# Four slots of expert 0 computed inside the drain of a decoder layer's attention part

### Which function is being tuned?

```python
x = layernorm(x + retention(x, past_kv, W_qkv, gn_weight, gn_bias))     # 32 sequences, 128 tokens, 256 channels, 16 heads
x = layernorm(x + cross_attention(x, ctx_1024, Wq, Wk, Wv, Wo, bo))      # causal, 16 heads
# mixture of experts: 8 experts, hidden size 1024, the two best experts of each token
probs = softmax(xf @ router_w.T)
topk_probs, topk_idx = top_k(probs, 2)
topk_probs = topk_probs / sum(topk_probs)
combine = zeros((N, E)).at[arange(N)[:, None], topk_idx].add(topk_probs)
h = gelu_new(einsum('nc,ech->neh', xf, w_fc) + b_fc)
out = einsum('neh,ehc->nec', h, w_proj) + b_proj
x = layernorm(x + einsum('nec,ne->nc', out, combine))
```

### What does the change do?

- Of expert 0's rows, those of the first 27 sequences fill four early slots at the head of DRAM's row buffer, padded ahead; SyncE loads the first of them in the last attention step.
- The drain is written out by hand on each engine. Slot 0 of the expert part starts behind the last sequence's attention values, and the rest of that sequence's stages run beside slots 0 and 1, as does the table of counts.
- The weights of expert 0 are split one piece a step in steps 21 to 28, those of expert 1 are loaded three steps earlier than before.
- The two halves of the output share one PSUM bank; turned rows go into the bank of `ps_prep`.
- The exponential of the gap between the two best scores moves from ScalarE to a power operation on GpSimd.
- The experts are written out one by one. Each engine loads the eight slot counts into registers once, TensorE beside the third early slot, VectorE and ScalarE beside the fourth, and the number of slots before an expert is a sum of registers.

```diff
-SPLIT = B - 4
-SPLITS = 2
-DRAIN = 4
+SPLIT = B - 11
+SPLITS = 1
 START_IDLE = 9
 DRAIN_IDLE = 3
-CHANGE_IDLE = 64
+EARLY = 4
+EARLY_SEQ = 27
+MOST = 2 * N_TOK // SLOT + E + EARLY
 BITS = 10 * P + 2 * TW
+SMALL = 2 * P + 33
...
+        ps_xs = ps_prep
+        ps_out = [bank_g[:, half * C:(half + 1) * C] for half in range(HALVES)]
...
+        def count(eng, e):
+
+            return eng.value_load(tab_i[0:1, 0, e:e + 1], min_val=1, max_val=N_TOK // SLOT)
+
+        def experts(body, slots):
+
+            g = EARLY
+            for e in range(E):
+                body(e, e % 2, slots[e], g, e + 1 < E, e + 2 < E)
+                g = g + slots[e]
 
...
+            def early_rows(g):
+
+                if g:
+                    sp.wait_ge(s["rows_turned"], g + EVER)
+                    sp.wait_ge(s["meta_ready"], g + EVER)
+                    apart(sp)
+                sp.dma_start(rows[:, :, :],
+                             sent_flat[g * SLOT:(g + 1) * SLOT, :].rearrange("(h p) c -> p h c", p=P))\
+                    .then_inc(s_rows, 16)
+
             def step(k):
                 if k >= 0:
                     run(load, At(k + 3))
+                if k == B - 1:
+                    for r in range(4):
+                        sp.wait_ge(s_sent[r], 32 * len(range(r, EARLY_SEQ, 4)))
+                    early_rows(0)
                 run(store_total, At(k - 3))
+                if k == 0:
+                    for g in range(EARLY):
+                        sp.dma_start(sent_flat[g * SLOT:(g + 1) * SLOT, :].rearrange("(h p) c -> p h c", p=P),
+                                     pad_row).then_inc(s["early_padded"], 16)
+                if k == B:
+                    early_rows(1)
+                if k == B + 1:
+                    early_rows(2)
+                if k == B + 2:
+                    early_rows(3)
...
-                if k == B + 1:
-                    pe.wait_ge(s["v_out"], B)
-                if k > B:
-                    step_drained(k)
-                    return
...
-            idle(CHANGE_IDLE)
-            pe.wait_ge(s["chain_first"], 1)
-            pe.sem_inc(s["rows_turned"], EVER)
-            turn_rows(0)
-
...
+            def proj(g, j, whi, wlo):
+                if j == 0:
+                    pe.wait_ge(s["y_biased"], HALVES * g + EVER)
+                pe.wait_ge(s["h_split"], HC * g + j + 1 + EVER)
+                at = NCH * H + j * C
+                for half in range(HALVES):
+                    cols = slice(half * P, (half + 1) * P)
+                    for n, (v, w) in enumerate(((h_hi, whi), (h_lo, whi), (h_hi, wlo))):
+                        last = mm(ps_out[half], v[j % 4][:, cols], w[:, at:at + C],
+                                  start=(j == 0 and n == 0 and half == 0), stop=(j == HC - 1 and n == 2 and half == HALVES - 1))
+                last.then_inc(s["y_done"], 1)
+
+            def slot(g, par, beside=None):
+                pe.wait_ge(s["xs_ready"], g + 1)
+                for j in range(HC + 3):
+                    if j < HC:
+                        fc(g, j, w_hi[par], w_lo[par])
+                    if j >= 3:
+                        proj(g, j - 3, w_hi[par], w_lo[par])
+                    if j == 5:
+                        turn_rows(g + 1)
+                    if beside:
+                        beside(j)
+
+            def rank_out(j):
+
+                if j == 0:
+                    logits(At(B - 2))
+                if j == 1:
+                    o_turn(At(B - 1))
+                if j == 3:
+                    att_back(At(B - 1))
+                if j == 4:
+                    att_proj(At(B - 1))
+                    rank(At(B - 2))
+                if j == 8:
+                    x2_turn(At(B - 1))
+                if j == 10:
+                    logits(At(B - 1))
+
+            def rank_last(j):
+
+                if j == 3:
+                    rank(At(B - 1))
+
+            def drain():
+
+                idle(DRAIN_IDLE)
+                att_back(At(B - 3))
+                x1_turn(At(B - 1))
+                idle(DRAIN_IDLE)
+                att_proj(At(B - 3))
+                qx(At(B - 1))
+                att_scores(At(B - 2))
+                rank(At(B - 4))
+                x2_turn(At(B - 3))
+                max_scores(At(B - 1))
+                logits(At(B - 3))
+                pe.sem_inc(s["rows_turned"], EVER)
+                turn_rows(0)
+                att_values(At(B - 2))
+                max_turn(At(B - 1))
+                pe.wait_ge(s["qx_out"], B)
+                idle(DRAIN_IDLE, to=bank_g)
+                o_turn(At(B - 2))
+                idle(DRAIN_IDLE, to=bank_g)
+                att_back(At(B - 2))
+                idle(DRAIN_IDLE, to=bank_g)
+                att_proj(At(B - 2))
+                att_scores(At(B - 1))
+                rank(At(B - 3))
+                idle(DRAIN_IDLE, to=bank_g)
+                x2_turn(At(B - 2))
+                idle(DRAIN_IDLE, to=bank_g)
+                att_values(At(B - 1))
+
+            steps(step, between)
+            pe.wait_ge(s["v_out"], B)
+            drain()
+            pe.wait_ge(s["w_ready"], HC)
+            pe.wait_ge(s["att_exp"], 4 * B)
+            slot(0, 0, rank_out)
+            slot(1, 0, rank_last)
+            slots = []
+
+            def count_next(j):
+
+                if j == 3:
+                    pe.wait_ge(s["tab_ready"], 1)
+                if j >= 3:
+                    slots.append(count(pe, j - 3))
+
+            slot(2, 0, count_next)
+            for g in range(3, EARLY):
+                slot(g, 0)
+
+            def expert(e, par, n_slots, before, has_next, has_after):
...
+            def copies_last(j):
+
+                if j == 3:
+                    att_back_out(At(B - 1))
+                if j == 6:
+                    x2_T_out(At(B - 1))
+                    x2_again(At(B - 1))
+
...
+            act.wait_ge(s["got_small"], 16)
+            steps(step, between)
+            drain()
+            act.wait_ge(s["consts_expert"], 16 * CONSTS_EXPERT)
+            act.sem_inc(s["h_done"], EVER)
+            slot(0, 0, None, copies_last)
+            for g in range(1, EARLY - 1):
+                slot(g, 0)
+            act.wait_ge(s["tab_ready"], 1)
+            slots = []
+            slot(EARLY - 1, 0, None, lambda j: slots.append(count(act, j)))
+
...
+                if c.n == EARLY_SEQ - 1:
+                    V.tensor_scalar(filled[:, 0:1], filled[:, 0:1], float(EARLY * SLOT), None, ALU.max)

...
+            def last_norms(j):
+
+                if j == 0:
+                    lg_out(At(B - 2))
+                if j == 1:
+                    att_norm(At(B - 1))
+                if j == 2:
+                    pick(At(B - 2))
+                if j == 4:
+                    ln2_stats(At(B - 1))
+                    put(At(B - 2))
+                if j == 5:
+                    ln2_norm(At(B - 1))
+
+            def last_places(j):
+
+                if j == 0:
+                    lg_out(At(B - 1))
+                    pick(At(B - 1))
+                if j == 2:
+                    put(At(B - 1))
+                if j == 3:
+                    table()
+
...
+            steps(step)
+            drain()
+            dve.wait_ge(s["consts_expert"], 16 * CONSTS_EXPERT)
+            slot(0, 0, None, last_norms)
+            slot(1, 0, None, last_places)
+            for g in range(2, EARLY - 1):
+                slot(g, 0)
+            dve.wait_ge(s["tab_ready"], 1)
+            slots = []
+            slot(EARLY - 1, 0, None, lambda j: slots.append(count(dve, j)))
+
...
+                ch.link(G.tensor_tensor(gap_e[:, :], base_e, gap[:, :], ALU.pow))
...
+            def drain():
+
+                rstd(At(B - 3), l2rstd[:, :], l2var[:, :], "ln2_var", "ln2_rstd")
+                shares(At(B - 4))
+                send(At(B - 4))
+                shares(At(B - 3))
+                rstd(At(B - 2), l2rstd[:, :], l2var[:, :], "ln2_var", "ln2_rstd")
+                send(At(B - 3))
+                shares(At(B - 2))
+                rstd(At(B - 1), l2rstd[:, :], l2var[:, :], "ln2_var", "ln2_rstd")
+                send(At(B - 2))
+                for r in range(4):
+                    pool.wait_ge(s_total[r], 16 * len(range(r, EARLY_SEQ, 4)))
+                add(0, 0)
+                shares(At(B - 1))
+                send(At(B - 1))
+                add(1, 0)
+                pool.wait_ge(s["tab_ready"], 1)
+                slots.extend(count(pool, e) for e in range(E))
+                for g in range(2, EARLY):
+                    add(g, 0)
+
```

More of the change, by code:

```diff
@@ L103, in decoder_kernel @@
         w_lo0 = sb("w_lo0", [P, WROW], f32r)
+        rows = sb("rows", [P, HALVES, ROW])
+        meta_next = sb("meta_next", [P, HALVES, 2])
+        meta = sb("meta", [P, HALVES, 2])
+        meta_i = sb("meta_i", [P, HALVES], u32)
+        h_f = [sb(f"h_f{i}", [P, SLOT]) for i in range(2)]
```

(156 more changed lines are left out.)

199 lines of the change are left out of this document (42 added, 157 removed).

### Where does the old version spend its time?

How to read it: one execution, slowest core, us unless ns; L and a number is a source line. 1 busy time by engine, 2 the same in 40 slices (tenths; PEclk the granted TensorE clock), 3 DMA queues, 4 the chain that set the end, 5 groups by cost and what they waited for, 6 DMA issues and landing times.

```text
span 1060.7 us, 31797 instructions
## 1 busy us (share of the span) xinstructions
PE 979.8 (92%) x11554; PEld 876.7 (83%) x11560; DVE 641.8 (61%) x1951; ACT 588.5 (55%) x1565; POOL 359.1 (34%) x599
## 2 busy tenths in 40 slices
PE   6999999999999999999887999999999999999960
PEld 4778888888888888888654999999999899999960
DVE  3467676676776676767743645565464655564436
ACT  3455555555655555556531656565565665565534
POOL 1124443444444444444433122222323222223223
PEclk9899999999999999999999999999999999999985
DMA  6001231111111111110032144422525342522227
GB/s 235 32 24 50 87 137 52 62 42 51 62 37 57 47 47 63 41 37 33 16 120 76 32 95 84 120 49 41 138 40 137 84 86 40 129 43 48 45 36 316
DMA packets 55831, 78.73 MB, mean 74 GB/s; under 512 B 5616, under 2 KB 44784, under 8 KB 55472
## 3 DMA queue, kind: packets, MB, share of 16 engines
q1 hardware_dynamic: 39984, 57.45, 16.9%
q0 software_dynamic: 13536, 18.16, 9.9%
q10 hardware_dynamic: 2208, 1.73, 0.6%
HBM read 51.04 MB, written 28.66 MB: 75 GB/s over the span
## 4 chain that ended last, share of the span: by engine, by line
PE 66%; DVE 15%; issue 6%; ACT 4%; POOL 4%; DMA 3%; ACTq 1%; DVEq 0%; POOLq 0%; SPq 0%
PE bank L699 17%; PE bank L710 16%; DVE row_max L945 7%; PE bank L437 5%; PE bank L552 3%; PE bank L452 3%; PE bank L427 3%; PE bank L597 3%; PE bank L505 3%; PE bank L477 3%; ACT h_f L909 2%; PE bank L583 2%; PE bank L472 2%; POOL grstd L1238 2%; DVE x_pre L976 1%
## 5 line engine op out<-in xcount | busy, mean ns | idle before, releaser
L903 ACT ACTIVATE h_hi<-bank,bfc_s 128x256 fp32r<-128x256 f32 x288 | 140.1, 487 | 175.0 <-PE bank L699 171.0
L1306 POOL DMA_INDIRECT residual_sum<-y_w,meta_i x72 | 117.6, 1634 | 340.9 <-DVE y_w L1182 330.0
L1158 DVE TENSOR_TENSOR h_lo<-h_f,h_hi 128x256 fp32r<-128x256 f32 x288 | 122.6, 426 | 176.6 <-ACT h_f L909 156.9
L699 PE MATMUL bank<-xs_hi,w_hi 128*128 128x256 f32 x576 | 166.4, 289 | 16.5 <-DVE xs_lo L1140 9.4
L699 PE MATMUL bank<-xs_lo,w_hi 128*128 128x256 f32 x576 | 162.7, 282 | 0.0
L710 PE MATMUL bank<-w_hi,h_lo 128*128 128x256 f32 x576 | 162.6, 282 | 0.0
L710 PE MATMUL bank<-w_hi,h_hi 128*128 128x256 f32 x576 | 162.5, 282 | 0.0
L699 PE MATMUL bank<-xs_hi,w_lo 128*128 128x256 f32 x576 | 161.2, 280 | 0.0
L710 PE MATMUL bank<-w_lo,h_hi 128*128 128x256 f32 x576 | 161.0, 280 | 0.0
L909 ACT ACTIVATE h_f<-bank,bfc_s 128x256 f32<-128x256 f32 x288 | 140.1, 487 | 0.0
L699 PEld LDWEIGHTS bank<-xs_hi,w_hi 128*128 128x128 f32 x576 | 108.4, 188 | 19.5 <-issue 19.5
(11 more groups left out here) (170 smaller groups left out, 1985.1 us busy)
## 6 DMA issues: line engine op xcount, KB each, us to landing
rows<-sent_rows SPq DMA_DIRECT2D x37, 258.0 KB
xcT<-in_turned SPq DMA_DIRECT2D x32, 256.0 KB, 2.9
w_raw<-in_w_fc SPq DMA_DIRECT2D x8, 1024.0 KB
w_raw<-in_w_proj SPq DMA_DIRECT2D x8, 1024.0 KB
x_t<-in_x SPq DMA_DIRECT2D x32, 128.0 KB, 2.7
residual_sum<-x_row SPq DMA_DIRECT2D x32, 128.0 KB, 1.8
last_in<-residual_sum SPq DMA_DIRECT2D x8, 512.0 KB, 7.5
result<-last_out SPq DMA_DIRECT2D x8, 512.0 KB, 2.7
```

Source lines behind the costliest of these rows:

```text
L699: last = mm(ps_h[j % 4][:, 0:SLOT], w[:, at:at + P], v[:, k, :], start=(n == 0), stop=(n == 3 * NCH - 1))
L903: A(h_hi[j % 4][:, :], ps_h[j % 4][:, 0:SLOT], ACT.Gelu_apprx_tanh, bias=bias)
L1158: V.tensor_tensor(h_lo[j % 4][:, :], h_f[j % 2][:, :], h_hi[j % 4][:, :].bitcast(f32), ALU.subtract).then_inc(s["h_split"], 1)
L1306: G.indirect_dma_start(total, bass.IndirectOffsetOnAxis(meta_i[:, half:half + 1], 0), y_w[:, half, :], None, compute_op=ALU.add)\
```

### What were the times without the change?

| | |
|---|---|
| Time, median of 3 runs | 1063.76 us (1062.62 to 1063.82) |
| Profiled execution, own time | 1062.52 us |
| Its span | 1060.7 us, granted clock 0.979 |
| PE busy | 979.8 us (92%) |
| DVE / ACT / POOL busy | 641.8 / 588.5 / 359.1 us |
| 0 to 520 us | attention steps; PE busy 69.00 of 70 us between 400 and 470 us |
| 520 to 540 us | PE busy 15.75 us, granted clock 0.83 |
| 540 to 560 us | PE busy 15.81 us, granted clock 1.00 |
| 640 to 1000 us | expert slots; PE busy 346.34 us with 2,898 matmuls (96 and 4 transposes a slot), granted clock 1.00 |
| 1040 to 1061 us | last norms; PE idle |
| Matmuls of one kind in the expert part | x576, 16 a slot, so 36 slots |

### What happened to the run time?

Run time went down by 1.5%.

The changed kernel takes 1047.93 us (median of 4 runs, 1043.98 to 1048.77) against 1063.79 us (1062.62 to 1064.88): a ratio of 0.9847, 95% interval 0.9826 to 0.9868, or 15.9 us less. The profiled execution took 1047.56 us, with a span of 1045.7 us against 1060.7 us.

A forecast was written before the change was run, and what follows sets the result against it. It took the order of dependent work, not TensorE's throughput, to bound the kernel where the change acts, TensorE after that. 28.6 - 4 - 2 - 1 + 3 = 24.6 us less, hence 1,039.5 us; expected 1,040 us, between 1,031 and 1,050.

The forecast's parts named there:

- The gap of 28.6 us leaves the path: Between last attention values (551.5 us) and first expert matmul (580.06 us): up to 28.6 us leave the path.
- Six slots of expert 0 stay six: Expert part: expert 0 has six slots, four early slots of 1,024 fill, and 36 slots stay 36.
- Slots 0 and 1 give back 6 us for the chain mixed into them: Slot 0: 4 us more for seven chain stages and the Gelu table load; slot 1: 2 us for VectorE's table of counts.
- The drain grows by 1 us: The drain ahead of the expert slots was to take 1 us more.
- The experts' starts gain 3 us net of the loads inside slot 2: Between experts TensorE waits 7.2 us for issue; eight loads inside slot 2 replace sixteen, 3 us net gain.
- the weight splitting still rides on each expert's first slot: At each expert's first slot: the 6.5 us of waits behind xs_lo were to stay.
- The power operation on GpSimd at 0: One extra GpSimd power operation a sequence, put at 0 us.
- The way to a slower kernel: Four early slots: gaps drop the granted clock to 1.2 GHz, 12.4 us more each, about 1,089 us; slower chance 0.04.

### Why was the prediction right, and 8 us too hopeful?

The prediction was 1040 us, between 1031 and 1050 us, by a sum of 24.6 us less (from 1063.8 us that gives 1039.2 us; it wrote 1,039.5). Measured were 1047.9 us, 15.9 us less. The direction and the main mechanism hold, and the range held the time; two costs were not in the sum. In what follows a slot's "turn" is TensorE's transposition of its rows, which it does beside the slot before, and the marks are those of the profiled executions.

The main cause of the gain is that the first expert slots no longer wait for the last sequences' rows. With everything else left in place, but the last stages done ahead of slot 0 and the first rows loaded only when all rows are in DRAM, the kernel took 1065.98 us, a little over the time before (1063.2 us in the same series of runs). With the early rows alone put back it took 1051.99 us, so these are worth 14.0 us; with the last stages beside slots 0 and 1 as well, 1047.93 us, which is 4.1 us more gained (5.6 us by the turn of slot 3's rows).

That the time fell into the range owes something to luck. The two missing costs, 5.5 and 4.8 us, come to 10.3 us, and the range left 10 us above 1040; the gain at the experts' starts, taken too low, made up for part of them.

- **The gap of 28.6 us leaves the path.** Right. From the last attention values' start to the first expert matmul it was 29.6 us before and is 1.2 us now, 28.4 us less.
- **Six slots of expert 0 stay six.** Right: TensorE turned rows 37 times in both kernels.
- **Slots 0 and 1 give back 6 us for the chain mixed into them.** Right: 6.1 us, from -20.8 us at the first expert matmul to -14.7 us at the turn of slot 3's rows. The figure is a net one: the splitting of expert 1's weights, 1.5 us, left slot 0 for slot 4, which the prediction did not say. Without the mixing the same stretch takes 31.5 us instead of 37.8 us.
- **The drain grows by 1 us.** Undersized: it grew by 2.0 us, for another reason than the added work. From GpSimd's first stage to the last attention values it took 530.0 us before and 532.0 us in the changed kernel. Five profiled executions of the changed kernel and its variants had a granted clock of 0.55 to 0.64 in 540 to 550 us and took 530.2 to 532.4 us; the two with 1.00 there took 527.8 and 528.6 us. So without this low stretch the drain is 1.3 to 2.1 us shorter than before (where the clock was low earlier, 0.81 in 530 to 540 us), and with it mostly longer. The prediction had the clock only as a danger to the four slots.
- **The experts' starts gain 3 us net of the loads inside slot 2.** Undersized. The seven intervals across a start are shorter by 7.0 us, and by 8.6 us without the low clock in the first of them; 5.2 us is what is left of that behind slot 6. The eight loads beside slot 2 cost nothing. With TensorE's loads put back at each start, the kernel took 1054.29 us, 6.4 us more, and its issue waits came back (4.9 us in eight). The error was to charge the loads beside slot 2 at the price they have at a start. That matmuls queued ahead hide them there is the likely reason; no run shows it by itself.
- **Missing: the start.** The sum began at the drain and took nothing for the first microseconds. But the change puts four padding stores of 258 KB among the first loads, makes GpSimd wait for them ahead of its first stage, and puts two stores of its own behind that. Its first stage began at 25.98 us and not at 20.50 us. With GpSimd's wait alone moved behind the first steps it began at 24.70 us, for the last weights still landed 2.2 us later than before, behind the same stores. With the stores and the waits moved behind the first steps it began at 21.31 us, and the last slots came 4.4 us earlier. The first steps are a chain with no slack, though TensorE is 98% busy from 60 us on (334.82 of 340 us).
- **Missing: 4.8 us between the turns of slots 5 and 6.** The prediction said that the weight splitting still rides on each expert's first slot, and stopped there. It did not ask when the next weights would then be issued. With two slots of expert 0 left behind the early ones, 2 MB of weights go onto SyncE's queue just ahead of the rows of expert 1, which take 7.61 us instead of about 2.7 us, and TensorE waits 3.2 us; about 1.5 us are the splitting, which stood beside slot 0 before. Behind the wait the clock is low for a while (0.64 in 636 to 640 us), which costs 1.6 us more. With the splitting one slot earlier the wait and the low clock behind it vanished, the three intervals around them were 4.4 us shorter, and the kernel took 1042.23 us.
- **The power operation on GpSimd at 0.** Right so far as the traces show: the chain in the step before the drain is 5.65 us later than before (the row maxima of the last sequence but one start at 528.63 and not at 522.98 us), and the 5.5 us of the start account for nearly all of it. No run took that operation alone.
- **The way to a slower kernel, TensorE's clock at 1.2 GHz for four slots.** It did not happen in the slots. The granted clock was 1.00 from 560 to 620 us. It fell in the drain instead, to 0.58 in 540 to 550 us, after 10 us in which TensorE was busy for 7.90 us with short matmuls between waits; and behind the wait for rows, to 0.64 in 636 to 640 us.

The sum with what was measured: 5.5 + 2.0 - 28.4 + 6.1 + 4.8 - 5.2, and 0.1 at the end, is -15.1 us, against -15.0 us in the span.

### What carries over to other kernels?

Where two phases are joined by a scatter, a wait and a reload, give the second phase work that needs only what was scattered earlier; that was worth 14.0 us here, and mixing the remaining dependent stages into the first slots another 4.1 us, though 6.3 of their 11.9 us came back as longer slots. Then follow every transfer that the change adds or moves up to what it shares: the queue at the kernel's start, where the first stages had no slack and 5.5 us were lost, and the order on the queue later on, where a load of 2 MB ahead of one of 258 KB kept TensorE waiting for 3.2 us. Taking slots away from a sequence also removes the distance that let its weight loads land unseen.

### What did the runs show of the hardware?

- **The granted clock in the drain differs between executions.** The windows' rows of TensorE (window, its us, PE busy, granted clock, DMA share, GB/s) of the changed kernel:

```profile
530.00:540.00 10.00, 7.90 (x66) 0.83 0.08 28
540.00:550.00 10.00, 9.19 (x98) 0.58 0.12 41
550.00:560.00 10.00, 8.81 (x98) 0.91 0.18 54
```

  and of the one with only GpSimd's wait moved, whose work there is the same:

```profile
530.00:540.00 10.00, 9.14 (x84) 0.84 0.12 41
540.00:550.00 10.00, 9.03 (x142) 1.00 0.20 55
550.00:560.00 10.00, 6.97 (x76) 1.00 0.12 42
```

  The means lie between the two levels of 1.2 and 2.4 GHz. The first two row turns were 26.70 us apart in the first and 23.72 us in the second, so the low stretch costs about 3.0 us there. It stood in the profiled executions of the changed kernel, of the one with TensorE's loads at the starts (0.55), of the one with the stores later (0.60), and of the two with the last stages ahead of slot 0 (0.64, and 0.62 without early rows). With the weights split earlier there was 1.00 in 540 to 550 us but 0.83 in 560 to 570 us, and the interval was 25.29 us. The runs of the changed kernel spread over 4.8 us, those of the kernel before over 2.3 us. The mean granted clocks go with this: the three runs of the changed kernel with a mean of 0.971 took 1047.56 to 1048.77 us, the one with 0.976 took 1043.98 us. Where in the kernel their clock was low, only the profiled executions show. Why it is low in some executions and not in others stays open. The Trainium skill, in "TensorE: Matmul & The Clock Gate", section "What's actually happening", says that the number of slow matmuls at a kernel's start varies from run to run of the same kernel. No run here shows that for the start; these rows show a like variation in the drain.

- **A wait of 3.2 us in the expert part cost 1.6 us more than itself.** TensorE had been busy throughout the slots, waited for rows up to 637.2 us, and ran at a granted clock of 0.64 in 636 to 640 us; the interval behind the wait was 13.49 us against 11.86 to 11.89 us. With the weights split one slot earlier there was no wait, the clock was 1.00 in 630 to 640 us, and the interval was 11.88 us.

- **A slot of some experts takes 11.95 us, of others 11.82 us, with the same instructions.** In all runs of the changed kernel and its variants the slots of experts 1, 3, 5 and 7 that split no weights show row turns 11.94 to 11.96 us apart; in the kernel before all such slots have 11.80 to 11.81 us. Over eleven such intervals in the changed kernel that is 1.5 us. Its cause stays open.

- **Eight register loads on TensorE between matmuls of a slot cost nothing** (11.82 us for that slot), while two at a start cost 0.8 to 0.9 us.
